# Decoder layer on one core: attention weights and denominators in one 32-column block, one pass of norm statistics, router without the softmax division

### What does this kernel compute?

```python
x = x + attn(_layernorm(x))                      # 16 query heads share one key/value head, 64 keys
# cross attention: 32 heads of 8, keys and values from ctx, rope on q and k
logits = einsum('bqhd,bkhd->bhqk', q, k) * scale
w = softmax(logits)                              # over 64 keys
x = x + einsum('bhqk,bkhd->bqhd', w, v).reshape(...) @ Wout + bout
# experts: 16 in 4 groups of 4
scores = softmax(xt @ gate_w.T)
group_scores = scores.reshape(T, 4, 4).max(-1)   # the 2 best groups are kept
masked = where(emask, scores, 0.0)
w, eidx = top_k(masked, 4)
w = w / (w.sum(-1, keepdims=True) + 1e-20)
x = x + sum_e cw[:, e] * swiglu_e(xt) + swiglu_shared(xt)
```

### What was edited?

It has four parts.

1. The block of weights of a pair of heads is 32 columns: 16 of values and, at columns 16 and 17, ones for the two denominators. One matmul of each pair and sequence gives both, into its own 32 rows and columns of PSUM. VectorE turns that bank in 32x32 blocks, takes reciprocals, multiplies and turns back. ScalarE's two passes and the Newton step are gone.
2. The first norm's statistics of tiles 2 to 15 are made together in the first step, and their reciprocal roots in one go on 14 columns in the second.
3. The router chooses on exp(x - max) instead of on the softmax; the sum comes in at the 1e-20 term.
4. TensorE does the shared expert's lift behind the queries instead of ahead of them.

```diff
@@ gpsimd: blocks @@
-            pool.memset(onesblk[:], 0.0).then_inc(S["vblk_set"], 1)
...
+                pool.memset(vblk[64 * hp:64 * hp + 64, :, :, 16 + hp:17 + hp], 1.0).then_inc(S["vblk_set"], 1)
@@ scalar @@
+            def rsqrt_rest():
+                act.wait_ge(S["agg0"], T)
+                act.activation(lnv_x[:, 2:T], mv_x[:, 2:T, 1], ACT.Ln, bias=EPS).then_inc(S["lnv0"], 1)
+                act.wait_ge(S["lnv0"], 3)
+                act.activation(rs_x[:, 2:T], lnv_x[:, 2:T], ACT.Exp, scale=-0.5).then_inc(S["rs00"], 1)
...
-            def denominators(t):
-                act.wait_ge(S["av_done"], t + 1)
...
-                act.activation(lden[:], B4[:, D:2 * D], ACT.Ln).then_inc(S["lden_done"], 1)
-                act.wait_ge(S["lden_done"], t + 1)
-                act.activation(rden[:], lden[:], ACT.Exp, scale=-1.0).then_inc(S["rden_done"], 1)
...
-                if more(n):
-                    rsqrt(0, n + 1)
+                if n == 0:
+                    rsqrt(0, 1)
+                if n == 1:
+                    rsqrt_rest()
@@ vector @@
+            def stats_rest():
+                dve.wait_ge(S["c1_in"], 176)
+                for t in range(2, T):
+                    ln_stats(0, t)
+                for t in range(2, T):
+                    ln_aggregate(0, t)
+            def ln_rest():
...   three scalar_tensor_tensor on 128x14
@@ best_groups @@
-                dve.reciprocal(lrs[:], lsum[:]).then_inc(S["r_step"], 1)
-                if t is not None:
+                dve.reduce_max(gmax[:, 0:GROUPS], lex[:].rearrange("p (g e) -> p g e", g=GROUPS), AX.X).then_inc(S["r_step"], 1)
+                if t is not None and k:
                     ln_step1(k, t)
                 after(d, 1)
-                dve.tensor_scalar(prb[:], lex[:], lrs[:], None, ALU.mult).then_inc(S["r_step"], 1)
...
@@ weigh_experts @@
-                dve.tensor_scalar(wsum1[:], wsum[:], 1e-20, None, ALU.add).then_inc(S["r_step"], 1)
+                dve.scalar_tensor_tensor(wsum1[:], lsum[:], 1e-20, wsum[:], ALU.mult, ALU.add).then_inc(S["r_step"], 1)
@@ weighted_sum @@
                 dve.wait_ge(S["av_done"], c + 1)
-                dve.wait_ge(S["rden_done"], c + 1)
+                dve.transpose(avT[:].rearrange("p b r -> p (b r)"), B4[:]).then_inc(S["avT_step"], 1)
+                dve.wait_ge(S["avT_step"], 3 * c + 1)
+                dve.reciprocal(rden[:], avT[:, :, 16:18]).then_inc(S["avT_step"], 1)
+                dve.wait_ge(S["avT_step"], 3 * c + 2)
+                dve.tensor_tensor(o2.rearrange("p (b h d) -> p b h d", h=2, d=HD),
+                                  avT[:, :, 0:16].rearrange("p b (h d) -> p b h d", d=HD),
+                                  rden[:, :, :, None].to_broadcast([P, 16, 2, HD]), op=ALU.mult).then_inc(S["avT_step"], 1)
+                dve.wait_ge(S["avT_step"], 3 * c + 3)
                 if not first(c):
                     dve.wait_ge(S["wout_done"], c)
-                dve.tensor_tensor(lden[:], B4[:, D:2 * D], rden[:], op=ALU.mult).then_inc(S["newton_step"], 1)
-                dve.wait_ge(S["newton_step"], 2 * c + 1)
-                dve.scalar_tensor_tensor(lden[:], lden[:], -2.0, rden[:], ALU.add, ALU.mult).then_inc(S["newton_step"], 1)
-                dve.wait_ge(S["newton_step"], 2 * c + 2)
-                dve.scalar_tensor_tensor(o2T[:], B4[:, 0:D], -1.0, lden[:], ALU.mult, ALU.mult).then_inc(S["o2T_ev"], 1)
+                dve.transpose(o2T[:], o2).then_inc(S["o2T_ev"], 1)
@@ vector, step @@
-                if more(n):
-                    if first(n - 1):
-                        dve.wait_ge(S["c1_in"], 176)
+                if n == 0:
                     ln_stats(0, n + 1)
                     ln_aggregate(0, n + 1)
...
                     dve.tensor_tensor(bo_s[:], SB[1][:, 0:D], bo_s[:], op=ALU.add).then_inc(S["bo2_done"], 1)
+                    stats_rest()
                 if live(0):
                     dve.wait_ge(S["pr1_done"], a + 1)
@@ tensor, av @@
                 for s_ in range(2):
                     q = slice(SEQ * s_, SEQ * s_ + SEQ)
-                    for o, weights in ((0, lambda cc: vblk[:, s_, cc, :]), (D, lambda cc: onesblk[:, cc % 2, :])):
...
-                                last = pe.matmul(B4[32 * j:32 * j + 32, o:o + SEQ], weights(cc), probT[:, cc, q],
-                                                 start=half == 0, stop=half == 1)
+                    for half in range(2):
+                        for j in range(4):
+                            cc = 8 * f + 2 * j + half
+                            last = pe.matmul(B4[32 * j:32 * j + 32, D * f:D * f + D].rearrange("p (b h t) -> p b h t", h=2, t=32)
+                                             [:, 2 * s_:2 * s_ + 2, half, :], vblk[:, s_, cc, :], probT[:, cc, q],
+                                             start=True, stop=True)
@@ tensor, step @@
                     shared_gate(early(n))
-                    shared_lift(early(n))
                 if live(1):
...
                     queries()
+                if early(n) is not None:
+                    shared_lift(early(n))
```

More of the change, by code:

```diff
@@ L118, in decoder_kernel @@
         ctxV = sb("ctxV", [P, P])
-        st = [sb(f"st{k}", [P, 6]) for k in range(3)]
+        st = [sb(f"st{k}", [P, 6]) for k in (1, 2)]
         ln = [(sb(f"mv{k}", [P, 2]), sb(f"lnv{k}", [P, 1]), sb(f"rs{k}", [P, 1]), sb(f"nt{k}", [P, 2]),
-               sb(f"rstd{k}", [P, 1])) for k in range(3)]
+               sb(f"rstd{k}", [P, 1])) for k in (1, 2)]
+        mv_x = sb("mv_x", [P, T, 2])
+        lnv_x = sb("lnv_x", [P, T])
+        rs_x = sb("rs_x", [P, T])
+        nt_x = sb("nt_x", [P, 2, T])
+        rstd_x = sb("rstd_x", [P, T])
         xn1 = sb("xn1", [P, D])
@@ L147, in decoder_kernel @@
         vblk = sb("vblk", [P, 2, 16, 32])
-        onesblk = sb("onesblk", [P, 2, 32])
         mS = sb("mS", [P, 4, 8])
@@ L151, in decoder_kernel @@
         mT = sb("mT", [P, P], BF16)
-        lden = sb("lden", [P, D])
-        rden = sb("rden", [P, D])
+        avT = sb("avT", [P, 16, 32])
+        rden = sb("rden", [P, 16, 2])
         o2T = sb("o2T", [P, D])
@@ L161, in decoder_kernel @@
         lsum = sb("lsum", [P, 1])
-        lrs = sb("lrs", [P, 1])
-        prb = sb("prb", [P, E])
         gmax = sb("gmax", [P, 8])
@@ L205, in decoder_kernel @@
         y = [cosT[:, D * k:D * k + D] for k in range(RING)]
+        o2 = qr[:].rearrange("p f q -> p (f q)")
+        st_x = xn3[:, 0:6 * T].rearrange("p (t s) -> p t s", s=6)
         probT_flat = probT[:].rearrange("p c q -> p (c q)")
@@ L223, in decoder_kernel @@
             "ctxK_in ctxV_in cw_done dn_done eidf_done eidx_done fin_add fin_step gate_done hmask4_done inj_done kT1_ev "
-            "kT_done kblk_done kp_done ks_done lex_done lmx_done lnv0 lnv1 lnv2 lsh_done mT_ev mTp_done lden_done newton_step "
+            "kT_done kblk_done kp_done ks_done lex_done lmx_done lnv0 lnv1 lnv2 lsh_done mT_ev mTp_done avT_step "
             "macc_done max_done mhi_done mlo_done msel_done mx1_done nmx1_done nt0 nt1 nt2 o2T_ev "
             "out_done p1T_ev p1Tp_done p1_done u_done u_ev fold_step bo2_done pads_done pos_in pr1_done "
-            "pre_done prob_done qT_done q_done qkv1_done qs_done r_step rden_done row_done rs00 rs01 rs02 "
+            "pre_done prob_done qT_done q_done qkv1_done qs_done r_step row_done rs00 rs01 rs02 "
             "rstd0 rstd1 rstd2 rsum1_done rw_in s1_done s_done saT_done scattered0 scattered1 sdn_done sel_done sg_done "
@@ L236, in decoder_kernel, with ln_of @@
         S.update({f"fin{q}_in{k}": sem(f"fin{q}_in{k}") for q in range(2) for k in range(4)})
+        def ln_of(k, t):
+            if k:
+                return [buf[:] for buf in ln[k - 1]]
+            return mv_x[:, t, :], lnv_x[:, t:t + 1], rs_x[:, t:t + 1], nt_x[:, :, t], rstd_x[:, t:t + 1]
         def tile_of(buf, t):
@@ L427, in _ @@
             pool.memset(vblk[:], 0.0).then_inc(S["vblk_set"], 1)
-            pool.memset(onesblk[:], 0.0).then_inc(S["vblk_set"], 1)
-            pool.wait_ge(S["vblk_set"], 2)
+            pool.wait_ge(S["vblk_set"], 1)
             for hp in range(2):
[L431 to L435, removed]
+                pool.memset(vblk[64 * hp:64 * hp + 64, :, :, 16 + hp:17 + hp], 1.0).then_inc(S["vblk_set"], 1)
+            pool.wait_ge(S["vblk_set"], 3)
             wosum_half(pool, 0, "wosumP_step")
@@ L546, in rsqrt @@
             def rsqrt(k, t):
-                mv, lnv, rs, _, _ = ln[k]
+                mv, lnv, rs, _, _ = ln_of(k, t)
                 act.wait_ge(S[LN[k]["agg"]], t + 1)
@@ L598, in shared_silu @@
                 act.activation(sg, gate_bank(t)[:, 0:SIP], ACT.Silu).then_inc(S["sg_done"], 1)
-            def denominators(t):
-                act.wait_ge(S["av_done"], t + 1)
-                if not first(t):
-                    act.wait_ge(S["o2T_ev"], t)
-                act.activation(lden[:], B4[:, D:2 * D], ACT.Ln).then_inc(S["lden_done"], 1)
```

(73 more changed lines are left out.)

### What does the profiler show before the change?

One profiled execution on the slowest core, in us unless ns is written; L12 is line 12 of the kernel. 1 busy time (PEld: TensorE's weight loads), 2 busy tenths in 40 slices (PEclk: granted clock), 3 DMA queues, 4 the chain that ended last, 5 costly groups with the idle time before them and its releaser, 6 DMA issues. The chain is left out here.

```text
span 592.3 us, 17842 instructions
## 1 busy us (share of the span) xinstructions
PE 513.5 (87%) x6242; PEld 409.9 (69%) x6243; DVE 360.9 (61%) x1291; ACT 261.7 (44%) x728; POOL 277.8 (47%) x274
## 2 busy tenths in 40 slices
PE   2267989999999999999998947999999999999930
PEld 1145777888888888888887745777777777777720
DVE  4726788899888988889875883333333333333325
ACT  2264446645576455755564520334334433443310
POOL 1422126444563446534464243466665565666640
PEclk9969999999999999999997998999999999999985
DMA  8811103222132222323127012587766666666569
GB/s 259 248 43 56 58 19 95 94 76 72 71 103 85 85 71 73 104 76 94 49 95 225 12 67 87 105 157 156 140 107 106 108 113 109 108 102 117 93 128 341
DMA packets 57013, 63.79 MB, mean 108 GB/s; under 512 B 7793, under 2 KB 51057, under 8 KB 56817
## 3 DMA queue, kind: packets, MB, share of 16 engines
q1 hardware_dynamic: 42208, 42.50, 24.2%
q0 software_dynamic: 14448, 19.31, 19.3%
q10 hardware_dynamic: 288, 1.05, 0.5%
HBM read 34.61 MB, written 28.23 MB: 106 GB/s over the span
## 5 line engine op out<-in xcount | busy, mean ns | idle before, releaser
L1604 PE MATMUL scores<-up_s,xn1T 128*128 x316 | 106.7, 460 | 0.7 <-ACT xn1T L730 0.7
L527 POOL DMA_INDIRECT acc<-cosT,sinT x40 | 62.5, 1563 | 58.3 <-DMA acc<-cosT,sinT 27.0
L1613 PE MATMUL scores<-down_s,xn2T 88*128 x316 | 82.1, 382 | 0.6 <-ACT xn2T L738 0.6
L1189 DVE TENSOR_TENSOR xn<-xn,scores 128x176 f32<-128x176 f32 x79 | 26.7, 338 | 89.3 <-ACT xn L734 89.3
L490 POOL TENSOR_TENSOR kT<-kr,ks 128x256 f32<-128x256 f32 x16 | 11.6, 726 | 134.3 <-DVE ks L1092 134.3
L527 POOL DMA_INDIRECT acc<-cosT,probT x39 | 60.8, 1558 | 28.5 <-DVE cosT L1194 13.9
L1604 PEld LDWEIGHTS scores<-up_s,xn1T 128*128 128x128 f32 x316 | 53.7, 190 | 17.7 <-issue 0.9
L1613 PEld LDWEIGHTS scores<-down_s,xn2T 88*128 88x128 f32 x316 | 53.7, 190 | 6.1 <-issue 1.0
L738 ACT ACTIVATE xn2T<-scores 88x256 f32<-88x256 f32 x79 | 30.0, 380 | 56.6 <-PE scores L1620 56.6
L734 ACT ACTIVATE xn<-scores 128x176 f32<-128x176 f32 x79 | 25.1, 318 | 64.7 <-PE scores L1604 64.7
L550 ACT ACTIVATE lnv<-mv 128x1 f32<-128x1 f32 x48 | 9.5, 199 | 92.3 <-DVE mv L755 91.0
(11 more groups left out here) (219 smaller groups left out, 1153.4 us busy)
## 6 DMA issues: line engine op xcount, KB each, us to landing
up_s<-in_upw SPq DMA_DIRECT2D x16, 352.0 KB
sinT<-routed SPq DMA_DIRECT2D x40, 136.5 KB, 2.2
probT<-routed SPq DMA_DIRECT2D x39, 136.5 KB, 2.6
acc<-zeros SPq DMA_DIRECT2D x34, 128.0 KB
down_s<-in_downw SPq DMA_DIRECT2D x16, 176.0 KB
routed<-pad SPq DMA_DIRECT2D x17, 136.5 KB
xn3T_all<-acc SPq DMA_DIRECT2D x4, 512.0 KB, 5.4
out<-xres SPq DMA_DIRECT2D x4, 512.0 KB, 4.2
```

The source lines that it names most:

```text
L527: pool.indirect_dma_start(acc[k % 2], bass.IndirectOffsetOnAxis(ap=xg[k][:, D:D + 1].bitcast(I32), axis=0), y[k], None, compute_op=ALU.add ...
L1189: dve.tensor_tensor(act_, sil, SB[0][:, INTER:2 * INTER], op=ALU.mult).then_inc(S["a_done"], 1)
L1604: last = pe.matmul(SB[0][:, 0:2 * INTER], xgT[:, h * P:h * P + P], up_s[:, bass.ds(e, 1), h, :].rearrange("p a n -> p (a n)"), start=h == ...
L1613: last = pe.matmul(SB[1 + 2 * (k % 2)][:, 0:D], aT[:, h, :], down_s[:, bass.ds(e, 1), h, :].rearrange("p a n -> p (a n)"), start=h == 0, s ...
```

### How long did it take before?

| stage (us of the span) | PE busy | DVE busy | ACT busy | granted TensorE clock |
|---|---|---|---|---|
| 0 to 41: loads, tables, first tile | 13.27 | 19.28 | 16.11 | 0.90 |
| 41 to 108: the first steps | 59.03 | 51.67 | 30.23 | 0.98 |
| 108 to 316: full steps | 203.35 | 181.52 | 119.91 | 1.00 |
| 316 to 366: tail of the attention part | 37.46 | 33.31 | 17.01 | 0.86 |
| 366 to 568: routed experts | 199.32 | 64.83 | 78.45 | 1.00 |
| 568 to 592: last additions | 1.07 | 10.29 | 0.00 | 0.59 |

### Did it help?

The edit saved 1.7% of the run time.

The changed kernel takes 586.00 us (4 runs, 584.65 to 586.29) against 595.72 us before: 9.7 us less, ratio 0.9829, 95% interval 0.9811 to 0.9848. The profiled execution took 584.65 us, its span is 582.8 us.

What follows compares the result with a forecast made beforehand. The prediction took a full step as bound by TensorE's row of matmuls and two short waits; twelve full steps give 12 us, the three before and the tail 2, at most 0.5 lost: 582 us, between 577 and 588.

Steps and rivals of the forecast that it cites:

- TensorE's row binds, and 0.9 us of matmuls leave it: Full step: TensorE's row of matmuls sets its 18.84 us; 64 matmuls of the weighted sum go, 0.9 us.
- The queries end about 1.8 us earlier, and VectorE is there to rotate them: Full step: with the lift behind them, queries end about 1.8 us earlier; VectorE's rotation can start about 1.5 us earlier.
- The sum put 1.0 us on the start of the scores: Full step, first attention's scores on TensorE: 1.0 us taken for their start at 195.00.
- The router's and the norm's shorter rows are needed for that: VectorE ahead of the rotation: router's maximum first and norm's small steps gone let rotation start about 1.5 us earlier.
- The weighted sum falls from 2.3 to 1.8 us: Full step, after av(1): two turns, a reciprocal and a multiplication on 256 columns take 1.8 us instead of 2.3.
- Behind the scores TensorE has no gap to lose: Full step, TensorE after the scores: no gap to lose there, so the step gains 0.9 to 1.2 us.
- The sum had 0.9 to 1.2 us a step: Forecast gain of each full step, 0.9 to 1.2 us; twelve full steps give 12 us.
- The statistics fall into the first step's hole: First step: 14 statistics and aggregates, about 8.4 us, fall into VectorE's 8.10 us hole; at most 0.5 us lost.
- The routed experts stay as they are: Routed experts: no change in their part of the kernel.
- the parts ahead of and behind the full steps: The three steps before the full ones and the tail: another 2 us won.
- The rival forecast, slower by dear turns: 32x32 turns cost several times a copy, 1.6 us more for both: 0.55 us lost a step, 604 us; slower, chance 0.05.

### Why was the prediction right, and its size too large?

**The main cause of the outcome.** The kernel gets 9.7 us faster (595.72 to 586.00 us) because a full step shrinks from 18.84 to 18.02 us, and this needs two parts of the change together. Half of the weighted sum's matmuls go, with ScalarE's part in the chain behind them, and the shared expert's lift goes behind the queries, so that VectorE rotates them while TensorE does the lift. With the lift alone put back ahead of the queries the kernel took 596.45 us (step 19.02 us); with values and ones in two separate blocks again, and with them the old chain of denominators, it took 597.57 us (step 18.94 us). Each of these gives back the whole gain, and in the full step 0.1 to 0.2 us more; the shares of the two parts don't add up, since each only pays when the other has moved its own wait.

**TensorE's row binds, and 0.9 us of matmuls leave it: right.** In the trace the two halves of a tile's weighted sum, av(0) and av(1), have 32 matmuls each where they had 64.

**The queries end about 1.8 us earlier, and VectorE is there to rotate them: right.** They end 1.70 us earlier, and the rotation starts 1.70 us earlier in the step (7.12 to 5.42). The sum put 1.0 us on the start of the scores; they start 1.15 us earlier.

**The router's and the norm's shorter rows are needed for that: wrong.** With both made as before, the rotation starts 0.83 us later and the full step stays at 18.04 us. The turn of the weighted sum waits for the lift and av(1) anyhow, so it comes only 0.23 us later, and the multiplication behind it takes 0.43 us in place of 0.63 and ends where it ended. That holds as long as GpSimd's addition stands beside it (see below); without it the shorter rows could count, which no run shows. Their worth lies in the first steps, which have no shared expert: 3.5 us up to the start of step 4, of which 1.3 us show in the time (587.34 against 586.00 us, with overlapping ranges, 584.83 to 589.02 and 584.65 to 586.29, so that this small share is not settled).

**The weighted sum falls from 2.3 to 1.8 us: the term that was mis-sized.** From the end of av(1) to the end of the second turn it takes 2.45 us. The turns were estimated well (1.26 us at most estimated, 0.72 and 0.45 measured). The reciprocal of 32 columns takes 0.35 us, where a reciprocal of one column takes 0.16, and the multiplication takes 0.63 us, where one of 256 columns was taken at 0.42. Some 0.3 us are pauses: 0.20 ahead of the first turn, the rest between the operations.

**"Behind the scores TensorE has no gap to lose": the step that failed.** It has: TensorE's product for the cross attention's values uses the PSUM bank of the shared expert's product, which VectorE's sum frees three operations behind the weighted sum. TensorE waits there 0.32 us in each full step, where the kernel before has no wait, and of the 1.15 us won at the scores 0.82 us are left at the step's end. The sum had 0.9 to 1.2 us a step. What holds VectorE is not its own row but GpSimd: the multiplication, with two operands in SBUF, ends 9.37 us after the step's start whether the reciprocal is ahead of it or not (then it takes 1.03 us in place of 0.63). With GpSimd's additions moved away and the reciprocal left out, it ends at 9.09 at the latest, TensorE's wait is gone and full steps take 17.61 to 17.74 us. With the additions moved alone, two copies stand in their place, the multiplication takes 0.65 us, and nothing is won. The Trainium skill, SBUF — State Buffer, section "SBUF: two separate sides", has the rule: VectorE with two SBUF inputs and a GpSimd operation that reads SBUF share a port pair, and the one that comes second waits for the whole of the other's instruction. The trace agrees: the multiplication takes 0.43 us where it starts as the addition ends, 0.63 to 1.03 us where it starts earlier. In the kernel with the additions moved and the reciprocal left out, it takes 0.42 us in the step in which it starts 0.02 us ahead of GpSimd's copy, and the copy 0.66; where they start together it takes 0.71 and the copy 0.41. One case goes beyond the rule: with the lift put back, the multiplication starts while GpSimd's second addition runs, and yet ends 0.28 us behind the copy that starts 0.20 us after it; which of two that wait goes first stays open.

**The statistics fall into the first step's hole: right, and too dear.** 14 statistics and 14 aggregates take 5.6 us in a row (4.66 and 1.02, overlapping a little), not 8.4; a long row of equal operations costs 0.33 us each where one alone shows 0.42. 2.79 us of the hole are left.

**The routed experts stay as they are: not settled.** 12.0 us are won when the first routed tile starts. From there to the end the two profiled executions differ by 2.5 us the other way (224.91 and 227.44 us). The six experiments show 226.2 to 228.3 us there, also the two whose steps are as long as before, so this is not a price of the shorter step; whether the single profile of the kernel before was a lucky one is open. Of the gain ahead of it, 0.9 us is in step 0, whose length goes between 28.3 and 29.6 us over all eight traces without regard to the parts changed. So the forecast of 582 us was too low first by the full steps, where 8.9 us are won in eleven of them and 12 were put down, and then by the 2.5 us that the last part gives back; the parts ahead of and behind the full steps win 3.2 us where 2 were put down, some of it by the chance of step 0. The measured 586.00 us lie in the forecast range, 577 to 588 us, but near its slow end.

**The rival forecast, slower by dear turns, did not come:** both turns together take 1.17 us.

### What carries over to other kernels?

When two engines run their rows in step, sum a change up to the last wait between them, and not up to the first that it moves: here the scores came 1.15 us sooner and the step 0.82 us, because one bank was freed by a VectorE operation three places further on. Test parts of such a change by undoing each alone; two of them can each be worth the whole gain and nothing by themselves. Before leaving a short operation out of a row, look at what the other user of the same port does beside the next one: an instruction that takes longer than its twins elsewhere may be waiting inside its own busy time.

### What did the runs show of the hardware that I had not expected?

- A wait for the port shows as busy time. The same 128x256 multiplication took 0.43, 0.63, 0.65, 0.71, 0.87 and 1.03 us in six kernels, by what GpSimd did beside it, and no idle time stands ahead of it.
- A 32x32 turn of 128x512 float32 elements from PSUM takes 0.72 us, one of 128x256 from SBUF 0.45 us. By the difference that is 1.05 ns a column, if PSUM and SBUF sources cost the same, about the pace of an addition (1.20 us for 128x1024, 0.42 for 128x256, both in SBUF, 1.02 ns a column). The Trainium skill, Vector Engine (DVE) Microarchitecture Reference, section "The reshape front-end and per-opcode configuration", gives the turn one element per cycle and lane; that it keeps the pace of an addition fits this.
- A reciprocal is dear by the column: 0.35 us for 32 columns against 0.16 us for one, some 6 ns a column. The Trainium skill, VectorE: DVE Perf Modes, section "Walkthrough: the 8-slice pipeline in each mode", has it as an iterated division, which would fit; no run here looks inside it.
- Matmuls that write 64 columns in two strided runs of 32, as the changed weighted sum does, keep the pace: 32 take 0.65 us (185.96 to 186.61), where the first 32 of av(1) with unstrided output took 0.66 us (192.99 to 193.65).
